# Splitting the router weights on two engines, and copying the turned pair weights ahead of the next tile's cast

## The edit

VectorE's two instructions of step 1 become one of ScalarE in step 1 (the high part) and one of VectorE in step 2 (the low part). In ScalarE's step, the copy of the turned pair weights stands ahead of the high cast of tile s+2 instead of behind it.

```diff
@@ VectorE, extras(s)
-            if s == 1:
-                v.wait_ge(S("in_w1"), 16)
-                link(v.tensor_copy(w1_hi[:, :, :], w1_raw[:, :, :]), "w1s")
-                link(v.tensor_tensor(w1_lo[:, :, :], w1_raw[:, :, :], w1_hi[:, :, :].bitcast(F32), ALU.subtract), "w1s")
+            if s == 2:
+                v.wait_ge(S("w1s"), 1)
+                v.tensor_tensor(w1_lo[:, :, :], w1_raw[:, :, :], w1_hi[:, :, :].bitcast(F32), ALU.subtract).then_inc(S("w1s"), 1)
@@ ScalarE, step(s)
             if live(s - 1):
                 tanh_of(s - 1)
-            if live(s + 2):
-                high_x(s + 2)
             for b in range(NB):
                 if b % 2 and SLOT_STEP[b] + 1 == s:
                     turned_alpha(b, trX)
+            if live(s + 2):
+                high_x(s + 2)
+            if s == 1:
+                act.wait_ge(S("in_w1"), 16)
+                act.copy(w1_hi[:, :, :], w1_raw[:, :, :]).then_inc(S("w1s"), 1)
+            for b in range(NB):
                 if TOPK_STEP[b] + 1 == s:
                     exp_top(b)
```

## The computation

```python
x = x + tanh(concat(context(layernorm(x)), layernorm(x)) @ W_c.T)   # block 1
xn = layernorm(x)                                                    # block 2
h = gelu(concat([xn, slot_mean]) @ w1 + b1)          # w1: the router's first layer
logits = (h @ w2 + b2) / (abs(tau) + 0.1)
alpha = scatter(softmax(top8(logits)))               # weights of a row over 64 slots
slot_input = einsum('bts,btd->bsd', alpha, xn)
# ... GRU over the slots, attention among the slots, layernorm ...
out = x + einsum('bts,bsd->btd', alpha, slot_values) @ wo + bo
```

## Baseline

| | before |
|---|---|
| time, median of 3 runs (lowest to highest) | 348.28 us (347.82 to 348.68) |
| span of the profiled execution | 345.3 us |
| TensorE (PE) busy | 328.8 us, 95% |
| VectorE (DVE) busy | 249.3 us, 72% |
| ScalarE (ACT) busy | 200.6 us, 58% |
| GpSimd (POOL) busy | 209.5 us, 61% |
| granted TensorE clock, mean | 0.992 |

### Its profile

One profiled execution on the slowest core, in us unless ns is written; L12 is line 12 of the kernel. 1 busy time (PEld: TensorE's weight loads), 2 busy tenths in 40 slices (PEclk: granted clock), 3 DMA queues, 4 the chain that ended last, 5 costly groups with the idle time before them and its releaser, 6 DMA issues.

```text
span 345.3 us, 7118 instructions
## 1 busy us (share of the span) xinstructions
PE 328.8 (95%) x2320; PEld 284.0 (82%) x2320; DVE 249.3 (72%) x749; ACT 200.6 (58%) x406; POOL 209.5 (61%) x353
## 2 busy tenths in 40 slices
PE   8999998999999999999999999989999999999980
PEld 6697856999898989989989989977889886777750
DVE  5589897666787777878877877766944765578872
ACT  3567226477759679578587777676853345323420
POOL 5600247879687876875885785737674336136772
PEclk9999999999999999999999999999999999999996
DMA  7999866242424242232232300009700000000898
GB/s 274 277 348 388 296 194 208 68 122 63 121 64 122 62 125 64 72 113 61 84 101 63 91 5 2 0 0 338 251 2 1 0 2 0 0 2 1 323 345 307
DMA packets 40934, 42.79 MB, mean 124 GB/s; under 512 B 3245, under 2 KB 32045, under 8 KB 40898
## 3 DMA queue, kind: packets, MB, share of 16 engines
q1 hardware_dynamic: 38944, 40.19, 35.2%
q10 hardware_dynamic: 1666, 1.49, 1.3%
q0 software_dynamic: 288, 0.66, 0.6%
HBM read 32.18 MB, written 8.39 MB: 117 GB/s over the span
## 4 chain that ended last, share of the span: by engine, by line
PE 57%; POOL 11%; DVE 9%; issue 8%; ACT 6%; DMA 6%; SPq 1%; POOLq 0%; ACTq 0%; DVEq 0%
PE psum L456 13%; PE psum L457 13%; PE psum L458 13%; PE psum L1741 4%; PE psum L2003 3%; POOL hT_lo L599 3%; DMA xT<-in_xT 3%; PE psum L1770 3%; DMA encw<-in_enc,rowi 2%; PE psum L1721 2%; POOL X L604 2%; ACT th L1320 2%; POOL r2all L610 1%; PE psum L1805 1%; PE psum L1952 1%
## 5 line engine op out<-in xcount | busy, mean ns | idle before, releaser
L456 PE MATMUL psum<-GW_hi,hT_hi 128*128 128x292 f32 (+1 forms) x256 | 78.5, 307 | 0.0
L458 PE MATMUL psum<-GW_lo,hT_hi 128*128 128x292 f32 (+1 forms) x256 | 73.9, 289 | 0.0
L457 PE MATMUL psum<-GW_hi,hT_lo 128*128 128x292 f32 (+1 forms) x256 | 73.9, 289 | 0.0
L604 POOL TENSOR_TENSOR X<-X,th 128x512 f32<-128x512 f32 x32 | 38.2, 1193 | 28.4 <-ACT th L1320 28.4
L456 PEld LDWEIGHTS psum<-GW_hi,hT_hi 128*128 128x128 f32 x256 | 48.4, 189 | 1.4 <-issue 1.2
L457 PEld LDWEIGHTS psum<-GW_hi,hT_lo 128*128 128x128 f32 x256 | 48.3, 189 | 0.0
L458 PEld LDWEIGHTS psum<-GW_lo,hT_hi 128*128 128x128 f32 x256 | 48.1, 188 | 0.0
L971 DVE BATCH_NORM_STATS2 st<-X 128x6 f32<-128x512 f32 x32 | 22.2, 693 | 26.7 <-POOL X L604 26.6
L599 POOL TENSOR_TENSOR hT_lo<-xT,hT_hi 128x512 fp32r<-128x512 f32 x30 | 39.1, 1304 | 2.0 <-DVE stack L982 2.0
L456 PE MATMUL psum<-xhT_hi,w_hi 128*128 128x256 f32 x128 | 37.9, 296 | 0.8 <-issue 0.5
L457 PE MATMUL psum<-xhT_hi,w_lo 128*128 128x256 f32 x128 | 36.1, 282 | 0.0
(11 more groups left out here) (316 smaller groups left out, 909.6 us busy)
## 6 DMA issues: line engine op xcount, KB each, us to landing
xT<-in_xT SPq DMA_DIRECT2D x32, 256.0 KB, 2.9
X<-in_x SPq DMA_DIRECT2D x32, 256.0 KB, 3.5
out<-ost SPq DMA_DIRECT2D x32, 256.0 KB, 3.0
WhhT<-in_WhhT SPq DMA_DIRECT2D x1, 3072.0 KB, 12.7
WihT<-in_WihT SPq DMA_DIRECT2D x4, 768.0 KB, 8.6
Wo<-in_wo ACTq DMA_DIRECT2D x4, 256.0 KB, 3.0
WvpT<-in_WvpT SPq DMA_DIRECT2D x4, 256.0 KB, 3.7
WaT<-in_WaT SPq DMA_DIRECT2D x1, 1024.0 KB, 11.1
```

What stands on the lines that cost most here:

```text
L456: pe.matmul(out, w_hi, m_hi, start=start, stop=False)
L457: pe.matmul(out, w_lo, m_hi, start=False, stop=False)
L458: return pe.matmul(out, w_hi, m_lo, start=False, stop=stop)
L604: pool.tensor_tensor(tile_x(r), tile_x(r), halves(th[:, :]), ALU.add).then_inc(S("x2"), 1)
```

## Expected

TensorE was taken to pace the loop, so only its waits pay: 0.20 + 0.99 us, plus up to 0.31 us, gave about 1.3 us of a possible 1.5, hence 347.0 us, range 346.1 to 348.1.

## Measured

Faster: a run takes 0.61% less time than it did.

| | before | after |
|---|---|---|
| time, median of 6 runs each (lowest to highest) | 347.78 us (347.20 to 348.68) | 346.13 us (344.93 to 346.55) |
| span of the profiled execution | 345.3 us | 344.2 us |
| granted TensorE clock, mean | 0.992 | 0.996 |

The ratio after to before is 0.9939, 95% interval 0.9922 to 0.9956: 0.61% faster, some 2.1 us of 347.78. Timed again beside the experiments, the same kernel gave 0.9962 (0.9933 to 0.9990): 0.38%, some 1.3 us.

What follows compares the result with a forecast made beforehand.

Steps and rivals of the forecast that it cites:

- Main cause: Loop, early steps: VectorE's w1 cast and subtraction delay tile 0's second statistics, and through GpSimd and ScalarE make TensorE wait.
- 0.20 + 0.99 us: Steps 2 and 3: TensorE's two waits for ScalarE's normalised tile xh, both saved by moving the w1 pieces.
- up to 0.31 us more: Step 17: TensorE's wait for the pair weights' copy, cut by up to 0.31 us with the copy ahead of a cast.
- The stop of 0.20 us in step 2: Before step 2's row turn: TensorE's wait for ScalarE's normalised tile, 0.20 us, claimed to be saved.
- The stop of 0.99 us in step 3: Before step 3's row turn: TensorE's wait for ScalarE's normalised tile, 0.99 us, claimed covered by step 2's chain gain.
- The gain should reach the end: Steps after the edits: TensorE paces them, so about 1.3 us of a possible 1.5 should reach the end.
- tile 0's second statistics would start about 3.0 us earlier: VectorE, step 1: without the high cast (1.81 us) and low subtraction (1.23 us) ahead, these statistics start about 3.0 us earlier.
- The prediction's bound: Step 2: TensorE's context product, ending near 52.2, bounds tanh, so the chain gains nearer 1.5 than 3 us.
- ScalarE's cast: ScalarE, step 1: the high cast of w1 takes some 1.1 us, within 3.37 us idle after the hT_hi cast.
- the way to the other side that the prediction named: Step 2: low subtraction delays tile 1's statistics 1.23 us, the 0.99 us wait grows, kernel near 349.3 us; slower: chance 0.06.

## Review

### Why the prediction was right or wrong

The prediction was 347.0 us, 1.3 us less than 348.28 us: two stops of TensorE in steps 2 and 3 (0.20 and 0.99 us) would go with the w1 pieces, and a third, in step 17, in part. Measured were 346.13 us beside 347.78 us, and a ratio of 0.9939, some 2.1 us less.

**Main cause: right.** TensorE paces the loop, and VectorE's two w1 pieces in step 1 held up tile 0's second statistics and so, through GpSimd and ScalarE, TensorE's row turns. The distances that follow are between TensorE's turns of the softmax weights in two steps. The w1 part alone made the way from step 0 to step 3 1.26 us shorter (1.24 us with the whole change) and gave a ratio of 0.9968. The copy of the pair weights alone made step 16 to 17 0.52 us shorter and nothing else that its trace shows. The two together made the way from step 0 to step 31 1.57 to 1.70 us shorter, in three profiles of kernels that hold the whole change.

**The step that failed is the sum, "0.20 + 0.99 us" and "up to 0.31 us more", the last counted as about 0.1.** It came to 1.3 us, and the loop gained 1.57 to 1.70 us. Its terms were mis-sized in both directions:
- The stop of 0.31 us in step 17 was worth 0.49 us. The idle time printed on TensorE's row starts at the modelled end of the matmul before, and unhindered matmuls do not wait for that end. In the kernel before, the row turn of step 17 started 0.59 us after the start of the product ahead of it; in the kernel after it starts 0.12 us after, although that product is printed as 0.28 us long (rows below, before and after). The Trainium skill, "Perfetto Trace Analysis", "Tensor Engine Instruction (MATMUL, LD_WEIGHTS)", says that the end of a TensorE instruction is estimated from its size and a delay and not observed; these rows agree.

```profile
143.03 0.28 PE L458 MATMUL psum<-xhT_lo,w_hi 128*128 128x256 f32 x1
143.62 0.63 PE L1770 MATMUL psum<-ident,xh 128*128 128x128 f32 x4 [0.31 <-ACT alT L1339]
```

```profile
142.82 0.28 PE L458 MATMUL psum<-xhT_lo,w_hi 128*128 128x256 f32 x1
142.94 0.60 PE L1773 MATMUL psum<-ident,xh 128*128 128x128 f32 x4
```

- The stop of 0.20 us in step 2 was worth 0.52 us from step 0 to step 2: 0.27 us ahead of the row turn and 0.25 us behind it. Before, the next product started 0.66 us after the start of the row turn, now 0.41 us after; in step 3, where the row turn waits for ScalarE in both kernels, it is 0.62 and 0.63 us. The product behind the row turn of step 2, before and after:

```profile
54.92 0.37 PE L456 MATMUL psum<-GW_hi,hT_hi 128*128 128x292 f32 x1
```

```profile
55.30 0.38 PE L456 MATMUL psum<-GW_hi,hT_hi 128*128 128x292 f32 x1
```

- The stop of 0.99 us in step 3 did not go, though step 2's gain was said to cover both: 0.28 us are left, and step 2 to 3 gained 0.72 us. The low part in step 2 delays GpSimd's residual (1.80 us instead of 1.19 us), and that delays tile 1's scales and normalisation. With the low part left in step 1 the residual took 1.19 us, but the statistics came later and 0.73 us of the stop stayed.
- "The gain should reach the end" left out a loss of 0.35 us ahead of TensorE's last product. VectorE's program became shorter by one cast and two semaphore waits, and a gap of 0.46 us instead of 0.11 us opened on VectorE at 242 us. With a needless copy and two waits added the gap was 0.11 us again and the way to the last product 0.35 us shorter. The stores behind that product took 7.92 to 8.74 us, so whether the 0.35 us reach the kernel's end is not shown.

How much of the loop's gain the whole kernel keeps stays open. The first timing showed 0.61% (0.44 to 0.78%, some 2.1 us), the second 0.38% (0.10 to 0.67%, some 1.3 us), and that 1.3 us had been forecast is in part luck, as the terms were off both ways. A scatter ahead of the change is the likely reason for the difference. The start of the loop lay between 41.66 and 44.25 us in eight profiles; in the one that began latest TensorE had waited 1.82 us for a gather, and its granted clock was 0.50 from 18 to 21 us, where the others have 1.00. The timed executions differ in their mean granted clock too, and the time goes with it: of the kernel before, timed 35 times beside the second timing, the eight with a mean granted clock of 0.990 or less took 349.4 us in the median, the other 27 347.4 us. Of the whole change one of six was such in the first timing and four of twelve in the second, whose other eight took 345.6 us, 1.8 us less than 347.4. The clocks of the kernel before in the first timing are not on record, so this cause of the difference is argued, not shown.

**That tile 0's second statistics would start about 3.0 us earlier** failed too: it was 1.95 us in the whole change. Some 1.1 us of the high cast's 1.81 us was a wait for GpSimd (moved to where GpSimd was idle at its start, it took 0.69 us), and the softmax instructions ahead inherited it. It cost nothing: with 3.06 us, in the run of the w1 part alone, TensorE's stop in step 3 was the same 0.28 us. The prediction's bound, that TensorE's context product of step 2 then holds up the tanh, stood: in the trace of the whole change and in that of the w1 part alone the tanh of step 2 started 0.04 us after that product's printed end and 1.97 us after TensorE's turn of step 1, where it had been 3.86 us.

**ScalarE's cast** was estimated at 1.1 us in idle time; it took 1.05 us and 2.41 us of idle time remained. Moving the pieces out of step 1 was not enough without it: with both on VectorE in step 2 the low part took 2.10 us, GpSimd's low part 2.28 us, TensorE stopped 1.13 us in step 3, 0.40 us of the 1.24 us by step 3 were left, and the ratio was 0.9994 (0.9971 to 1.0016). That is the way to the other side that the prediction named, tile 1's statistics held up; the change itself shows only its beginning, the 0.28 us.

### What to carry to other kernels

Size a stop of a pipelined engine by the distance between two fixed instructions around it, not by the idle time printed in its row: here printed stops of 0.20 and 0.31 us were worth about half a microsecond each. Before moving a cast off a busy engine, see whether its duration is work or a wait for the engine beside it, because another instruction can inherit a wait. Differences of half a per cent need a second timing, several profiles and a look at each execution's granted clock: start-up alone moved by 2.6 us here.

### What the runs showed of the hardware that was not expected

In these rows VectorE and GpSimd took turns, whole instruction by whole instruction. With both w1 pieces in step 2, GpSimd's residual ran from 54.11 to 55.38 us; VectorE's low part, started at 54.36, ended at 56.46, 1.1 us after it, and GpSimd's next instruction, started at 55.34, ended at 57.62, 1.2 us after that. Even 36 columns took 1.20 us in such a wait, where 0.26 us is usual. VectorE's statistics, with one input, were not slowed beside GpSimd's low part (0.69 us from 47.81 us on, in the run of the w1 part alone). The Trainium skill, "SBUF — State Buffer", "Who interferes with whom", says that a VectorE instruction with two SBUF inputs contends with a GpSimd instruction that reads SBUF, that casts and tensor_scalar can too, and that who is first keeps the shared ports for its whole instruction; these rows agree in the whole-instruction waits. Which of the two goes first the printed starts do not tell when they lie close: with the whole change VectorE's softmax instruction started at 47.62 us, GpSimd's residual at 47.67, and VectorE waited (1.29 us); with the w1 part alone they started at 46.48 and 46.52, and VectorE took its usual 0.26 us.

One VectorE cast and two semaphore waits fewer in step 1 went with a gap of 0.46 us, instead of 0.11 us, at one instruction 190 us later, in all four such kernels; what happens at that place was not tried.
